# Convolution of a two-phase graph kernel: transposes of the weighted adjacency of row blocks 2 and 3 moved from TensorE to VectorE and DMA, projections spread over four PSUM banks

### What is the reference?

```python
u = jnp.einsum('bid,bjd->bij', h, h) / temper
a = jax.nn.softmax(u, axis=-1)
delta = a * adjacency_matrix                      # the weighted adjacency
attn = delta / (jnp.sum(delta, axis=-1, keepdims=True) + 1e-10)
hl = h @ wl.T + b_l
hs = h @ ws.T + b_s
hr = h @ wr.T + b_r
diag_a = jnp.diagonal(attn, axis1=1, axis2=2)
ctx = (jnp.einsum('bij,bjd->bid', attn * upper, hl) + diag_a[..., None] * hs
       + jnp.einsum('bij,bjd->bid', attn * lower, hr))
mean = ctx.mean(-1, keepdims=True)
var = ctx.var(-1, keepdims=True)
h = relu((ctx - mean) / jnp.sqrt(var + LN_EPS) * g + beta)
```

### Which lines change?

Row blocks 0 and 1 of `delta` are transposed on TensorE as before. Row blocks 2 and 3 are transposed by VectorE into `u_sb`, which turns every 32x32 block in place; the blocks then have to change places within each 128x128 square. The 12 pairs of differing 32-row groups are moved by 12 DMAs on SyncE's queue (each 32 partitions, 8 runs of 32 floats), the 4 groups that stay are copied by ScalarE. The target, `hopped_weights`, is the tile `h_full`. The high and low parts of blocks 2 and 3 are made from it after the last projection. The stores of the output and the loads of the next features and adjacency stand in a new order on SyncE's queue. From the second step on, projections use four PSUM banks (the two of the mixes and their own two), and TensorE runs up to three products ahead of VectorE's bias.

```diff
+        hopped_weights = h_full
...
-        AT_AFTER = {4: 0, 6: 1, 8: 2, 10: 3}
+        AT_AFTER = {4: 0, 6: 1}
+        STREAMED_AFTER = {1: 2, 2: 3}
+        HB = 32
+        HOPS = [(i, o) for i in range(P // HB) for o in range(P // HB) if i != o]
...
+        def bank_of_product(e, k):
+            return ps_rows[k % 2] if e == 0 else (ps_mixed + ps_rows)[k % 4]
+        def products_ahead(e):
+            return 1 if e == 0 else 3
...
         @block.sync
+            def store(i, q, following):
+                for r in range(R):
+                    sp.wait_ge(y_done, i * 2 * R + q * R + r + 1)
+                    sp.sem_inc(settled_sp, 1)
+                    sp.dma_start(out_v[i * 2 + q][:, r], y[:, r]).then_inc(stored, 16)
+                    if following:
+                        load_x1(i * 2 + 2 + q, q, r)
+            def hop_weights(e):
+                sp.wait_ge(streamed, e * 2 + 2)
+                sp.wait_ge(h_lo_ready, e * C + C)
+                for b_in, b_out in HOPS:
+                    sp.dma_start(hopped_weights[cols(b_out, HB), :, :].rearrange("p r (k q) -> p r k q", k=R)
+                                 [:, :, :, cols(b_in, HB)],
+                                 u_sb[cols(b_in, HB), :, :].rearrange("p r (k q) -> p r k q", k=R)
+                                 [:, :, :, cols(b_out, HB)]).then_inc(hopped, 16)
             def pair(i, leading, following):
...
+                for s in range(STEPS):
+                    e = i * STEPS + s
+                    if s == 0 and leading:
+                        store(i - 1, 1, True)
+                    if s == STEPS - 1:
+                        store(i, 0, following)
+                    hop_weights(e)
+                    if following and s >= 2:
+                        sp.wait_ge(delta_ready, e * R + R)
+                        sp.sem_inc(settled_sp, 1)
+                        load_adj(i * 2 + s, s - 2)
+                if not following:
+                    store(i, 1, False)
...
             def projections(e, l, chunks=()):      # TensorE
                 for k, (r, m) in enumerate(PRODUCTS):
-                    pe.wait_ge(full_ready, e * len(PRODUCTS) + max(k - 1, 0))
+                    pe.wait_ge(full_ready, e * len(PRODUCTS) + max(k - products_ahead(e), 0))
+                    if k == 0:
+                        pe.wait_ge(mixed_ready, e * R)
...
             def mix(e, r):                         # TensorE
+                if r < 2:
+                    pe.wait_ge(full_ready, e * len(PRODUCTS) + len(PRODUCTS) - 3 + r)
...
             def split_weights(e, r):               # ScalarE, r >= 2
+                act.wait_ge(hopped, (e + 1) * len(HOPS) * 16)
+                act.wait_ge(stayed, (e + 1) * (P // HB))
+                act.wait_ge(mixed_mm, e * R)
+                act.activation(at[:, r, 0], hopped_weights[:, r - 2, :].rearrange("p (k q) -> p k q", k=R),
                                ACT.Copy).then_inc(at_hi, 1)
+            def stay_weights(e):
+                act.wait_ge(streamed, e * 2 + 2)
+                act.wait_ge(h_lo_ready, e * C + C)
+                for b in range(P // HB):
+                    act.activation(hopped_weights[cols(b, HB), :, :].rearrange("p r (k q) -> p r k q", k=R)
+                                   [:, :, :, cols(b, HB)],
+                                   u_sb[cols(b, HB), :, :].rearrange("p r (k q) -> p r k q", k=R)
+                                   [:, :, :, cols(b, HB)], ACT.Copy).then_inc(stayed, 1)
...
                     for k, (r, m) in enumerate(PRODUCTS):   # ScalarE's list
-                        if k in AT_AFTER and AT_AFTER[k] == R - 1:
-                            split_weights(e, R - 1)
+                        if k == 8:
+                            stay_weights(e)
...
+                    split_weights(e, 2)
+                    split_weights(e, 3)
                     if s < STEPS - 1 or following:
                         features(e + 1, i, (s + 1) % STEPS)
...
+            def stream_weights(e, r):              # VectorE
+                dve.wait_ge(delta_ready, e * R + r + 1)
+                dve.wait_ge(u_mm, e * R + R)
+                dve.wait_ge(u_neg, e * R + R)
+                nc.vector.transpose(u_sb[:, r - 2, :], delta[:, r, :]).then_inc(streamed, 1)
...
+                        if k in STREAMED_AFTER:             # VectorE's list, in the loop over products
+                            stream_weights(e, STREAMED_AFTER[k])
...
+                    split_weights(e, 2)                     # after the loop and scale_x
+                    split_weights(e, 3)
                     following_step = s < STEPS - 1 or following
                     late = s in (0, STEPS - 1)
                     moments_of_mixed(i, e, s, 0)
```

More of the change, by code:

```diff
@@ L917, in convolution_phase @@
         rows_hi, rows_lo = sem("b_rows_hi"), sem("b_rows_lo")
+        streamed, hopped, stayed = sem("b_streamed"), sem("b_hopped"), sem("b_stayed")
         at_mm, at_hi, at_lo, at_diag_ready = sem("b_at_mm"), sem("b_at_hi"), sem("b_at_lo"), sem("b_at_diag_ready")
@@ L962, in load_adj @@
                 sp.dma_start(adj_sb[q][:, :, :], adj_v[b]).then_inc(adj_loaded[q], 16)
-            def pair(i, leading, following):
-                for q in range(2):
-                    if following:
-                        sp.wait_ge(delta_ready, i * STEPS * R + (2 + q) * R + R)
-                        sp.sem_inc(settled_sp, 1)
[L969 to L975, removed]
+            def store(i, q, following):
[13 more added lines that the diff above has]
+                                 [:, :, :, cols(b_out, HB)]).then_inc(hopped, 16)
+            def pair(i, leading, following):
+                for s in range(STEPS):
[7 more added lines that the diff above has]
+                        sp.wait_ge(delta_ready, e * R + R)
+                        sp.sem_inc(settled_sp, 1)
+                        load_adj(i * 2 + s, s - 2)
+                if not following:
+                    store(i, 1, False)
             for m, v in enumerate((bl, br, bs)):
@@ L1094, in features @@
                     pe.wait_ge(z_ready, e * R + R)
-                if c < 2:
-                    pe.wait_ge(at_hi, e * R - 1 + c)
-                    pe.wait_ge(at_lo, e * R - 1 + c)
+                if c < 2 and e > 0:
+                    pe.wait_ge(at_hi, e * R - R + 1 + c)
+                    pe.wait_ge(at_lo, e * R - R + 1 + c)
                 if c == 2:
@@ L1120, in projections @@
                 for k, (r, m) in enumerate(PRODUCTS):
-                    pe.wait_ge(full_ready, e * len(PRODUCTS) + max(k - 1, 0))
+                    pe.wait_ge(full_ready, e * len(PRODUCTS) + max(k - products_ahead(e), 0))
+                    if k == 0:
+                        pe.wait_ge(mixed_ready, e * R)
                     for c in range(C):
                         for n, (a, b) in enumerate(TERMS):
-                            last = nc.tensor.matmul(ps_rows[k % 2][:, 0:D], h_part[a][:, c, cols(r)],
+                            last = nc.tensor.matmul(bank_of_product(e, k)[:, 0:D], h_part[a][:, c, cols(r)],
                                                     w_part[b][l][:, m, c, :],
@@ L1134, in transpose_delta @@
                 pe.wait_ge(delta_ready, e * R + r + 1)
[L1135 to L1139, removed]
+                pe.wait_ge(h_lo_ready, e * C + C)
                 for k in range(R):
@@ L1195, in features @@
                         act.wait_ge(h_lo_ready, e * C + max(c - 1, 0))
+                        act.wait_ge(at_lo, e * R)
                         act.activation(h_full[:, c % 2, :], ps_t[c % 2][:, :], ACT.Relu,
@@ L1206, in copy_u @@
                 act.wait_ge(u_neg, e * R)
+                act.wait_ge(hopped, e * len(HOPS) * 16)
+                act.wait_ge(stayed, e * (P // HB))
                 act.activation(u_sb[:, k, :], ps_u[k % 2][:, :], ACT.Copy).then_inc(u_copied, 1)
@@ L1225, in split_weights @@
             def split_weights(e, r):
[L1227 to L1230, removed]
-                               ACT.Copy).then_inc(at_hi, 1)
+                if r < 2:
+                    act.wait_ge(at_mm, e * 2 + r + 1)
+                    if r == 0:
+                        act.wait_ge(mixed_mm, e * R)
+                    act.activation(at[:, r, 0], ps_t[r % 2][:, :].rearrange("p (k q) -> p k q", k=R),
+                                   ACT.Copy).then_inc(at_hi, 1)
+                    return
+                act.wait_ge(hopped, (e + 1) * len(HOPS) * 16)
+                act.wait_ge(stayed, (e + 1) * (P // HB))
+                act.wait_ge(mixed_mm, e * R)
+                act.activation(at[:, r, 0], hopped_weights[:, r - 2, :].rearrange("p (k q) -> p k q", k=R),
+                               ACT.Copy).then_inc(at_hi, 1)
+            def stay_weights(e):
[6 more added lines that the diff above has]
+                                   [:, :, :, cols(b, HB)], ACT.Copy).then_inc(stayed, 1)
```

(21 more changed lines are left out.)

### Where does the old version spend its time?

How to read it: one execution, slowest core, us unless ns; L and a number is a source line. 1 busy time by engine, 2 the same in 40 slices (tenths; PEclk the granted TensorE clock), 3 DMA queues, 4 the chain that set the end, 5 groups by cost and what they waited for, 6 DMA issues and landing times.

```text
span 2366.0 us, 54639 instructions
## 1 busy us (share of the span) xinstructions
PE 2336.1 (99%) x19542; PEld 2152.2 (91%) x19542; DVE 1825.0 (77%) x4560; ACT 1402.4 (59%) x3181; POOL 922.2 (39%) x963
## 2 busy tenths in 40 slices
PE   9999999999999999997999999999999999999998
PEld 8888888888888888886999999999999999999998
DVE  6777887877777787776778778697786886877867
ACT  5889998898899899886343333333323333333232
POOL 3322333222322333210536454545454544544544
PEclk9999999999999999999999999999999999999999
DMA  6456665655556655662102010010110100201000
GB/s 188 112 142 157 166 155 142 164 136 130 132 142 163 166 149 148 153 164 90 45 19 72 1 63 28 19 53 20 37 54 19 45 28 19 72 1 63 28 1 27
DMA packets 123643, 207.77 MB, mean 88 GB/s; under 512 B 18416, under 2 KB 63984, under 8 KB 123376
## 3 DMA queue, kind: packets, MB, share of 16 engines
q1 hardware_dynamic: 122864, 203.23, 32.6%
q10 hardware_dynamic: 512, 1.05, 0.2%
HBM read 78.39 MB, written 25.17 MB: 44 GB/s over the span
## 4 chain that ended last, share of the span: by engine, by line
PE 49%; DVE 2%; issue 1%; ACT 0%; DVEq 0%; SPq 0%; DMA 0%; POOLq 0%; POOL 0%
PE b_ps_rows L1124 25%; PE b_ps_mixed L1157 12%; PE ps_scores_or_u L39 8%; PE b_ps_t L1141 2%; PE b_ps_t L1101 2%; DVE x_res_or_z L1286 1%; PE ps_scores_or_u L1116 1%; DVE x_or_mixed L1357 0%; DVE b_bn_m L1364 0%; DVE h_lo L1292 0%; DVE b_mv_m L1369 0%; PE b_ps_mixed L1087 0%; DVE z_or_y L1392 0%; DVE z_or_y L1399 0%; DVE adj_or_delta L1308 0%
## 5 line engine op out<-in xcount | busy, mean ns | idle before, releaser
L617 ACT ACTIVATE a_probs<-a_probs,a_neg_max 128x512 f32<-128x512 f32 x768 | 554.1, 723 | 56.2 <-DVE a_neg_max L774 43.4
L471 PE MATMUL a_ps_probs_t<-ident,a_probs 128*128 128x128 f32 x3072 | 462.4, 273 | 4.8 <-ACT a_probs_t L610 3.1
L471 PEld LDWEIGHTS a_ps_probs_t<-ident,a_probs 128*128 128x128 f32 x3072 | 370.4, 140 | 88.3 <-issue 17.4
L1046 POOL TENSOR_TENSOR b_rows<-b_full,b_rows 128x384 fp32r<-128x384 f32 x256 | 277.8, 1085 | 336.6 <-ACT b_rows L1223 336.6
L610 ACT ACTIVATE a_probs_t<-a_ps_probs_t 128x512 f32<-128x512 f32 x592 | 350.1, 591 | 65.2 <-PE a_ps_probs_t L471 64.8
L460 PE MATMUL ps_scores_or_u<-a_stack 128*128 128x512 f32 x768 | 337.8, 440 | 3.5 <-DMA a_stack<-a_qk_src 2.0
L774 DVE CUSTOM_DVE_ANT_0 a_probs<-ps_scores_or_u,neg_adj_or_x 128x512 f32<-128x512 f32 x384 | 261.1, 686 | 91.8 <-PE ps_scores_or_u L460 84.2
L1223 ACT ACTIVATE b_rows<-b_full 128x384 fp32r<-128x384 f32 x256 | 134.3, 524 | 320.7 <-DVE b_full L1339 319.9
L774 DVE CUSTOM_DVE_ANT_0 a_probs<-ps_scores_or_u,a_neg_adj_odd 128x512 f32<-128x512 f32 x384 | 260.9, 685 | 82.2 <-PE ps_scores_or_u L460 80.3
L394 POOL TENSOR_TENSOR x_or_mixed<-x_or_mixed,x_res_or_z 128x384 f32<-128x384 f32 x60 | 61.0, 1016 | 454.8 <-DVE x_or_mixed L725 454.8
L1157 PE MATMUL b_ps_mixed<-b_rows,b_at 128*128 128x384 f32 x1152 | 227.4, 341 | 0.2 <-DVE b_w_lo L1263 0.2
(11 more groups left out here) (140 smaller groups left out, 5428.6 us busy)
## 6 DMA issues: line engine op xcount, KB each, us to landing
a_stack<-a_qk_src SPq DMA_DIRECT2D x760, 128.0 KB, 2.6
adj_or_delta<-in_adj_dram SPq DMA_DIRECT2D x16, 1024.0 KB, 9.3
x_or_own<-in_x_dram SPq DMA_DIRECT2D x16, 768.0 KB, 6.9
x_res_or_z<-in_x_dram SPq DMA_DIRECT2D x16, 768.0 KB, 5.0
x_dram<-x_or_mixed SPq DMA_DIRECT2D x64, 192.0 KB, 2.5
out_dram<-z_or_y SPq DMA_DIRECT2D x64, 192.0 KB, 2.3
b_adj_even<-in_adj_dram SPq DMA_DIRECT2D x8, 1024.0 KB, 5.0
b_adj_odd<-in_adj_dram SPq DMA_DIRECT2D x8, 1024.0 KB, 7.1
```

Source lines behind the costliest of these rows:

```text
L471: last = nc.tensor.transpose(ps_probs_t[u % 2][:, cols(k)], probs[:, u % 4, cols(k)], ident[:, :])
L617: act.activation(probs[:, n % 4, :], probs[:, n % 4, :], ACT.Exp, scale=-1.0, bias=neg_max[:, n:n + 1], accum_out=row_sum[:, par, r, h:h + ...
L1046: pool.tensor_tensor(rows[:, m, 1, r, :], full[:, k % 4, :], rows[:, m, 0, r, :].bitcast(F32), ALU.subtract).then_inc(rows_lo, 1)
```

### How long did it take before?

| | |
|---|---|
| time, median of 3 runs | 2369.76 us (2367.06 to 2370.54) |
| the profiled execution: its own time, its span | 2368.31 us, 2366.0 us |
| busy over the span: PE, PEld, DVE | 99%, 91%, 77% |
| busy over the span: ACT, POOL | 59%, 39% |
| DMA queue q1 | 122864 packets, 203.23 MB, 32.6% of 16 engines |
| convolution (from about 1130 us): transposes of `delta` (line 1141) | 512 matmuls of 128x128, 272 ns each |

### What happened to the run time?

The edit hardly moved the run time (-0.39%).

| | before | after |
|---|---|---|
| time, median | 2368.48 us of 6 runs (2367.06 to 2370.54) | 2359.99 us of 6 runs (2358.27 to 2361.92) |
| ratio to before, 95% interval | 1 | 0.9961 (0.9951 to 0.9970) |
| the profiled execution's span | 2366.0 us | 2357.7 us |
| busy over the span: PE, DVE, ACT, POOL | 99%, 77%, 59%, 39% | 98%, 78%, 62%, 40% |
| DMA queue q1 | 122864 packets, 203.23 MB, 32.6% of 16 engines | 227312 packets, 215.84 MB, 36.4% of 16 engines |

What follows compares the result with a forecast made beforehand. The prediction took TensorE to bound the convolution: 2369.8 us less 38 for 256 transposes plus 4 given back for VectorE's later splits, about 2336 us, range 2327 to 2376 us.

Steps and rivals of the forecast that it cites:

- TensorE bounds the convolution: From 1280 to 2340 us TensorE is busy 1057.86 of 1060 us, so work taken off it shortens the time while fed.
- Worth of a transpose: In the convolution, 0.150 us busy time each; 256 transposes taken off TensorE give 38 us, 1.2 us a step.
- Give-back of 4 us for VectorE's later splits: About 4 us in all of the gain is lost because VectorE makes its splits later.
- VectorE, 88% busy in the last step of a pair, comes close to the shortened step: Two added VectorE passes, estimated 1.4 us a step, bring it near the shortened step in a pair's last step.
- The hops fit, with 4 us or more to spare: Twelve issues at 0.43 us and some 3 us to land end at 1720 to 1724, before mixes need blocks 2 and 3.
- the rival of slow 128-byte runs: 3072 runs of 128 bytes a step pass slowly; hops land 5 us late in 16 steps, near 2412 us; slower 0.19.
- The four banks bring next to nothing: Four PSUM banks for the projections gain next to nothing, since TensorE hardly waited for the bias.

### Why was the prediction right in its direction and wrong in its size?

The forecast was 2336 us (2327 to 2376), 34 us faster: 38 us for 256 transposes taken off TensorE, less 4 us. Measured were 2360 us, 8.5 us faster. The time lies within the range, the gain is a quarter of the one forecast. The main cause: of a gain of 28 us in the projections, about 20 us were lost again. 12 us went to GpSimd's masks, which moved behind the projections and there held VectorE's norms; 7.7 us went to the order of SyncE's queue in the first step. With the masks of blocks 2 and 3 cut to 4 columns (which leaves out work) the kernel took 2347.3 us, with the first hops issued early 2353.2 us, and with both 2339.4 us.

- **TensorE bounds the convolution: right.** It was busy for 1057.86 of 1060 us before, and with both losses taken away it is again, for 1038.41 of 1040 us, at 29.6 us less.
- **Worth of a transpose: mis-sized.** The step took 0.150 us, busy time by count. The last 0.24 us of four transposes lie under the next matmul; by start times four cost 0.45 us, and the projections became 0.9 us shorter in a step, not 1.2. The term of 38 us measured 29. The Trainium skill, "Perfetto Trace Analysis", section "Identifying the Most-Contended Engine", states that matmul busy time is not a good measure of how close a kernel is to roofline, because pipelined instructions look smaller in the trace. For the price of four transposes this trace shows a miss the other way: 0.60 us busy against 0.45 us of delay.
- **Give-back of 4 us for VectorE's later splits: mis-sized, and by another mechanism.** The 4 us were worked out from no row, and the step did not ask what VectorE and GpSimd do to each other when they run at the same time. The masks follow the splits, so moving the splits behind the projections moved the masks into the mixes. There 31 adds of the variance took 0.45 to 0.81 instead of 0.16 us, each until a mask ended or a subtraction of GpSimd's (the low part of a projection) that now stands among the masks; 16 gain passes took 1.17 instead of 0.62 us beside the masks. Of the four steps that a pair of graphs takes, that costs in the third and the last, the steps of layer 1, where TensorE waits for the low part of the next features, which VectorE makes behind these passes: 5.0 and 6.9 us in all. In first and second steps there is no gain pass and the mixes stay at 11.79 us. With the masks cut to 4 columns the time fell by 12.7 us, and adds and gain passes were back at 0.16 and 0.62 us. The Trainium skill, "SBUF — State Buffer", section "Who interferes with whom", states that a VectorE instruction with two inputs in SBUF contends with a GpSimd instruction that reads SBUF, and that the pair of ports they share is an exclusive lock. The trace agrees: in one third step the add (both inputs in SBUF) ends at 1692.34 us, as the first of two masks does (1692.33), while the pass that reads the mix from PSUM takes 0.61 us with masks running or not.
- **VectorE, 88% busy in the last step of a pair, comes close to the shortened step: its two new passes did no harm.** With them cut from 699 to 200 ns the time was 2360.85 us, as with them whole. What the last steps lost came from the held passes above.
- **The hops fit, with 4 us or more to spare: they fit in the steady state with less to spare, and not in the first step.** The prediction took 0.43 us per issue; the hops, with 256 runs of 128 bytes, took 0.61 us, 8.2 us for twelve, and landed in the median after 2.0 us. In a last step ScalarE waited for them until 1726.6 us, the masks of block 2 were done at 1730.6, and TensorE began the mix that needs them at 1731.7: about 1 us to spare. So the rival of slow 128-byte runs didn't come about. Missed was that in the first step SyncE's list holds another wait ahead of them, a term that the sum had at nothing: 7.7 us lost once. About 5 us of it TensorE waited, and 2.15 us the next mix took longer, at a granted clock of 0.50 (the level of 1.2 GHz) that fell during that wait. 6.8 us came back when the first hops stood ahead of that wait of SyncE's.
- **The four banks bring next to nothing: right.** With two banks the time was 2360.68 us.

The masks were tried only by making them small, which takes away their time on GpSimd along with the collision. That GpSimd's later root of the variance is not what mattered rests on the trace of the changed kernel alone, where no row of VectorE's waits names GpSimd. TensorE waited for a mask itself only once, in the first step. An order that keeps the full masks and avoids the collision wasn't tried.

### What carries over to other kernels?

Price work that is taken off a pipelined engine by the distance between starts with and without it, not by its busy time. When work moves to a later place in the lists, follow what is released by it too: here the mask that follows a split landed on the one stretch where a waiting engine depends on VectorE. And read a queue's list from its first entry: a wait that is harmless in the steady state can hold the first round.

### What did the runs show of the hardware that was not expected?

An add of one element per partition on VectorE, with both inputs in SBUF, took up to 0.81 us, five times its 0.16 us, until GpSimd's subtraction of 1.01 us beside it had ended, and about 0.55 us beside masks of 0.75 us. Passes that read PSUM keep their time beside the masks: bias passes 0.55 us and splits 0.69 us. A DMA of 32 KB in 256 runs of 128 bytes between two tiles of SBUF took SyncE 0.61 us to issue, against 0.33 us for 192 KB stored in 128 rows of 1536 bytes, and landed in 2.0 us. Twelve issues in a row took 8.2 us, with a DMA share of 0.17 over the convolution: here the issue, and not the DMA engines, set the time of the twelve.
